# Up-projections of six feed-forward blocks in products of 256 columns instead of 512

### Which function is being tuned?

```
shared = jax.nn.silu(xf @ w1) * (xf @ w3) @ w2
...
h = jax.nn.gelu(jnp.einsum('nc,ech->enh', xf, W1e), approximate=False)
y = jnp.einsum('enh,ehc->enc', h, W2e)
routed = jnp.einsum('ne,enc->nc', combine, y)
return ((shared + routed) / (N_SHARED + K)).reshape(Bb, Tt, C)
```

### Which lines change?

`ffn` gets a parameter `width` (all tokens by default). The two batches of the stage S keep it; `fblock` passes T // 2 = 256. The loop over the two halves of tokens stands outside the loop over the chunks k, so for each bank 12 products of 256 columns go to its first half, and then 12 more, with the same weights loaded again, to its second. The count of semaphore updates is the same: the last product of the second half gives `u_ps` or `v_ps`.

```diff
             def ffn(S, b, xh, xl, banks, x_ready, sum_free, w13_ready=lambda h, i: None, w2_ready=lambda h: None, ups_first=False,
-                    before_sums=lambda: None):
+                    before_sums=lambda: None, width=T):
...
-                        for k in range(KC):
-                            if h == 0 and i == 0:
-                                x_ready(k)
-                            last_mm = mm3(bank[:], w13h[:, i, part, k, cols], w13l[:, i, part, k, cols], xh[:, k], xl[:, k],
-                                          k == 0, k == KC - 1)
+                        for n0 in range(0, T, width):
+                            toks = slice(n0, n0 + width)
+                            for k in range(KC):
+                                if h == 0 and i == 0 and n0 == 0:
+                                    x_ready(k)
+                                last_mm = mm3(bank[:, toks], w13h[:, i, part, k, cols], w13l[:, i, part, k, cols],
+                                              xh[:, k, toks], xl[:, k, toks], k == 0, k == KC - 1)
                         last_mm.then_inc(s_, 1)
...
             def fblock(b):
                 ffn(F, b, x1h, x1l, banks_f if first(b) else None, lambda k: pe.wait_ge(xf_lo, b * KC + k + 1),
-                    lambda t: pe.wait_ge(acc, t + 1 if first(b) else acc_before(b + 1) + (t + 1)))
+                    lambda t: pe.wait_ge(acc, t + 1 if first(b) else acc_before(b + 1) + (t + 1)), width=T // 2)
```

### Where does the old version spend its time?

One profiled execution on the slowest core, in us unless ns is written; L12 is line 12 of the kernel. 1 busy time (PEld: TensorE's weight loads), 2 busy tenths in 40 slices (PEclk: granted clock), 3 DMA queues, 4 the chain that ended last, 5 costly groups with the idle time before them and its releaser, 6 DMA issues.

```text
span 1059.1 us, 15148 instructions
## 1 busy us (share of the span) xinstructions
PE 1046.3 (99%) x5098; PEld 856.0 (81%) x5098; DVE 500.8 (47%) x1054; ACT 380.5 (36%) x655; POOL 153.9 (15%) x193
## 2 busy tenths in 40 slices
PE   8999999999999999999999999999999999999998
PEld 6667888887888888888888888788888888888887
DVE  4116547456235664566555663454434234342335
ACT  3113334341236665666566664312121121211211
POOL 2011487510000000000000000322200302002020
PEclk9999999999999999999999999999999999999999
DMA  9954697998226868886577654638303333033131
GB/s 319 385 208 157 228 329 289 316 297 241 60 52 194 269 200 228 254 266 203 163 204 224 201 160 119 199 120 236 114 8 80 119 79 119 0 81 117 40 119 40
DMA packets 150184, 186.20 MB, mean 176 GB/s; under 512 B 9838, under 2 KB 93806, under 8 KB 150150
## 3 DMA queue, kind: packets, MB, share of 16 engines
q1 hardware_dynamic: 138598, 151.13, 47.4%
q0 software_dynamic: 11552, 34.61, 9.7%
HBM read 118.09 MB, written 67.63 MB: 175 GB/s over the span
## 4 chain that ended last, share of the span: by engine, by line
PE 94%; DMA 2%; DVE 2%; issue 1%; SPq 0%; ACT 0%; ACTq 0%; DVEq 0%
PE K L1552 11%; PE K L1553 11%; PE K L1554 11%; PE M L1552 5%; PE L L1553 5%; PE Rb L1553 5%; PE M L1553 5%; PE M L1554 5%; PE Rb L1554 5%; PE Rb L1552 5%; PE L L1552 5%; PE L L1554 5%; PE M L1587 2%; PE M L1589 2%; PE M L1588 2%; PE Rb L1657 2%
## 5 line engine op out<-in xcount | busy, mean ns | idle before, releaser
L493 ACT ACTIVATE slf<-K 128x512 f32<-128x512 f32 x64 | 38.2, 598 | 204.1 <-PE K L1554 204.1
L498 ACT CAST gTh<-slf 128x512 fp32r<-128x512 f32 x64 | 39.8, 621 | 182.5 <-DVE slf L508 180.9
L833 POOL DMA_INDIRECT yb<-ys_d,pos_fix x64 | 61.9, 967 | 272.6 <-DVE total L1471 201.4
L1552 PE MATMUL M<-w2h,gTh 128*128 128x512 f32 x256 | 99.8, 390 | 0.5 <-DVE gTl L512 0.5
L1553 PE MATMUL M<-w2l,gTh 128*128 128x512 f32 x256 | 99.6, 389 | 0.0
L1554 PE MATMUL M<-w2h,gTl 128*128 128x512 f32 x256 | 99.6, 389 | 0.0
L1552 PE MATMUL K<-x1h,w13h 128*128 128x512 f32 x224 | 87.3, 390 | 1.1 <-ACT yo L987 1.1
L1553 PE MATMUL K<-x1l,w13h 128*128 128x512 f32 x224 | 87.2, 389 | 0.0
L1554 PE MATMUL K<-x1h,w13l 128*128 128x512 f32 x224 | 87.1, 389 | 0.0
L508 DVE TENSOR_TENSOR slf<-L,slf 128x512 f32<-128x512 f32 x32 | 22.1, 690 | 132.8 <-PE L L1554 128.3
L1398 DVE TENSOR_TENSOR e2l<-e2raw,e2h 128x512 fp32r<-128x512 f32 x64 | 41.3, 686 | 79.9 <-ACT e2h L966 79.9
(11 more groups left out here) (286 smaller groups left out, 2466.3 us busy)
## 6 DMA issues: line engine op xcount, KB each, us to landing
w2c<-in_L_cond_w_dram SPq DMA_DIRECT2D x8, 2048.0 KB, 11.2
e1raw<-in_L_cond_W1e_dram SPq DMA_DIRECT2D x16, 1024.0 KB, 6.9
e2raw<-in_L_cond_W2e_dram SPq DMA_DIRECT2D x16, 1024.0 KB, 5.7
xr<-xs_d SPq DMA_DIRECT2D x64, 256.0 KB, 4.5
ys_d<-yo SPq DMA_DIRECT2D x32, 512.0 KB, 7.1
x_d<-x1tok SPq DMA_DIRECT2D x9, 1024.0 KB, 5.6
xs_d<-zeros SPq DMA_DIRECT2D x8, 1024.0 KB, 8.4
xres<-x_d SPq DMA_DIRECT2D x8, 1024.0 KB, 5.8
```

Of the source, the lines that this page charges most:

```text
L493: nc.scalar.activation(slf[:, h % 2], U[h % 2][:], ACT.Silu).then_inc(ffn.silu, 1)
L498: nc.scalar.copy(gTh[:, h % 2], slf[:, h % 2]).then_inc(ffn.g_hi, 1)
L833: pool.indirect_dma_start(out=yb[:, c, :], out_offset=None, in_=ys_d, in_offset=bass.IndirectOffsetOnAxis(ap=pos_fix[:, c:c + 1].bitcast(U ...
L1552: mm(o, ah, bh_, start=start, stop=False)
```

### How long did it take before?

| | |
|---|---|
| median of 3 runs | 1063.1 us (1063.03 to 1063.34) |
| the profiled execution | 1061.3 us |
| its span, first to last instruction | 1059.1 us |
| TensorE matmul busy | 1046.3 us, 99% of the span |
| weight loads | 856.0 us, 81% |
| VectorE, ScalarE, GpSimd busy | 47%, 36%, 15% |
| granted TensorE clock, mean | 0.999 |

### What was predicted before the run?

TensorE, busy 99% of the span, was taken as the bound. Doubled products gave +2.7 us, loads, issue, chunks and Silu nothing; 1061.3 us became 1064.0, plus 1.8 to the runs' median: 1065.8 us, range 1061.5 to 1079.0.

### Did it help?

The edit cost 1.5% of the run time.

The changed kernel takes 1078.87 us (median of 7 runs, 1077.62 to 1079.6) against 1063.07 us (8 runs, 1061.9 to 1064.53): a ratio of 1.0147, 95% interval 1.0136 to 1.0159, some 15.8 us slower. The forecast was 1065.8 us. The measured time lies in the stated range, at its upper end (1079.0), and on the rival of a fixed price per product (1078.5). The range had been drawn out to that rival, so the time says nothing for the forecast's own mechanism.

A forecast was written before the change was run, and what follows sets the result against it.

The forecast's parts named there:

- a fixed price per product: Rival: in the up-projections 13.3 ns are paid at each change of weights, p = 120.0, +15.4 us, 1078.5 us; chance 0.27.
- the forecast's own mechanism: In the up-projections the excess goes nearly all by column streamed, p 113.3 to 115.5, 0 to +5 us; chance 0.57.
- The count and the path: Six blocks' up-projections: 2304 products of 256 columns replace 1152 of 512, all on TensorE's path; time moves 2304 x p - 261.1 us.
- The price p: Distance of two 256-column products in the up-projections, taken as 114.5 ns, a term of +2.7 us.
- the 13.3 ns: What stands on top of 512 / 2.4 = 213.3 ns in the 226.7 ns distance of the up-projections' products.
- The slope of 0.4345 ns per column: From recorded durations of 8- and 512-column products (170 and 389 ns); gave p = 115.4 and +4.8 us.
- The distance of 0.425 us at the lower clock: 512-column products while TensorE ran slowly: 512 / 1.2 = 426.7 ns with nothing on top, read as speaking for the column.
- a fixed step: A fixed step of the engine per product, which the prediction said would have shown at the lower clock too.
- The loads' floor: Up-projections' weight loads follow each other at 111.8 ns, hidden by 256 columns with 2 or 3 ns to spare; cost nothing.
- Issue: TensorE gets twice the instructions in the up-projections; 61 ns a pair was seen, so 114 ns is fine: nothing.
- The chunks, Silu and the rest at nothing: Tokens' chunks in blocks 0 and 1 are ready in time; Silu, product and rounding still read whole banks: nothing.
- The down-projections must stay at 226.7: Sign to check in the blocks: the down-projections' products keep their distance of 226.7 ns.

The follow-up runs named there:

- the quarters: Up-projections of the six blocks in four quarters, products of 128 columns each with a full load, against the kernel before: 1364.1 us (one run; before 1062.3).
- the 128-column parts: Up-projections of the six blocks in two unequal parts, 384 and 128 columns, in place of the changed kernel's halves: 1131.5 us (one run).
- the loads of 64 and 96: Changed kernel's halves of 256 columns with 64 or 96 columns of weights loaded in place of 128, remaining hidden features left out: 1063.8 us and 1071.0 us.

### Why was the prediction wrong in its price, and what it had right?

- **The count and the path**: right. 2304 products of 256 columns, all on the path, no wait added (the one wait of 1.1 us is there before and after), so the time moved by 2304 x p - 261.1 us, but for the 0.8 us of the last point.
- **The price p**: this step failed. I asked whether the 13.3 ns go by the column or by the product, took the column, and gave p = 114.5 and +2.7 us. It goes by the product: p = 120.0, 276.5 - 261.1 = +15.4 us of the 15.8 measured, as the rival had it, at a chance of 0.27 where the forecast had 0.57.
- **Why I chose wrongly.** The slope of 0.4345 ns per column came from two products of different kinds (8 columns of plain fp32, 512 of fp32r) whose ends the profile models; between two fp32r lengths it is 106 ns for 256 columns. The distance of 0.425 us at the lower clock is a true reading, and the quarters repeat it (427 ns for 512 columns in a stretch with the granted clock at 0.50, which is 512 / 1.2 and nothing on top). But I ruled out a fixed step because it "would have shown there too", and that was wrong: the price per product is 13.3 ns at the full clock and absent at the lower level.
- **The loads' floor**: right. 111 ns in the quarters and the 128-column parts, as in the earlier trace rows. 256 columns are above it, by 8 ns and not by 2 or 3, with loads starting with the product before.
- **Issue**: right for the change. In the quarters, with four times the products in the loop, its turns show, 3.8 us in all.
- **The chunks, Silu and the rest at nothing**: right. No wait of TensorE names them.
- **The down-projections must stay at 226.7**: not quite, they are at 228.1, 0.8 us in all.

Open: what the 13.3 ns are. Shown is that they come with each product that has a full fp32r load, at 256, 384 and 512 columns (256 and 512 in both stages), and not on top of a load's pace. That they go in proportion to the load, or come from the four-byte format alone, is refuted; why smaller loads and bf16 change them, and not always downwards, isn't shown.

### What carries over to other kernels?

On a stream of products that TensorE never leaves, the price of a split is the added products times what stands on top of their columns. Read that from start to start at the length at hand. Where only one length is in the trace, the price may go by the product, as it did here with full fp32r loads (13.3 ns at both lengths), or shrink with the columns, as it did for bf16 (11.7 ns at 512 columns, 6.7 at 256) and for loads of 64 (17 and 6.7): only a second length of the same format and load decides, so keep both in the range. Below the length that covers a load (here 111 ns, or (111 - 13.3) x 2.4 = some 235 columns, an estimate, as nothing between 128 and 256 was run) each product takes at least the time of its load. And runs that fit a theory by proportion, as the loads of 64 and 96 did with 256 columns, are worth a further point before it is believed.

### What did the runs show of the hardware?

- An fp32r product with a load of 128 x 128 costs N / 2.4 + 13.3 ns at 256, 384 and 512 columns (120.0, 174, 226.7 ns).
- bf16 products with a load each, their values four bytes apart, take 225 ns at 512 columns and 113.3 at 256, so 11.7 and 6.7 ns on top.
- Loading fewer weight columns can make long products slower: 512 columns take 230 ns with 64 or 96 loaded, 226.7 with 128.
- A bf16 load did not go ahead beside an fp32r product (it started with its own product, at 800.69); three products of mixed format took 0.70 us against 0.68.
- The first 5 products of 512 columns after a stretch of 256 took 232 ns each, the next 7 took 227.
- In the quarters, where the loads set the pace, the granted clock stood at 1.2 GHz from 666.5 to 710 and from 1014.6 to 1055.4 us, though TensorE is recorded as busy throughout them; ahead of the first stretch stands the wait of 1.5 us for the experts' banks and ahead of the second the 1.07 us at the loop's turn. Three other turns, of 0.7 and 1.0 us, were followed by no fall, and neither was the wait for the experts' banks in any other run here (1.1 to 1.6 us), so the wait alone doesn't decide. The up-projections' products stood 214 ns apart at that level and 111 at the full one.
